# A selective-scan layer on eight cores: y times w_out of six chunks moved from the last stage beside the last scans

### What is the reference?

```python
xz = x @ in_proj_w                        # 1024 -> 2*2048
xi, z = split(xz, 2)
xi = silu(causal_conv4(xi) + conv_b)      # = u
x_dbl = xi @ x_proj_w                     # dt (64), B (16), C (16)
dt = softplus(x_dbl[..., :64] @ dt_proj_w + dt_proj_b)
h = exp(dt * A) * h + (dt * u) * B        # scan over time, 16 states for each of 2048 channels
y = (sum_n h * C + u * D) * silu(z)
new_features = y @ out_proj_w             # 2048 -> 1024
fg = sigmoid(x @ fg_w + fg_b)
x = layernorm(x + fg * x + (1 - fg) * new_features)
p = max(softmax(x @ Wg + bg))
x = layernorm(x + (x @ We + be) * p)
```

### What was edited?

Six of the eight chunks' y @ w_out (NQ = 6) are computed in blocks 2 to 13 of the last half sequence, in 48 pieces of 16 matmuls, four pieces a block, with weights loaded in halves into the slots of the other projections; the results go through DRAM (nf_hbm, bf16), and the last stage subtracts them from x straight from SBUF. The casts of w_out come earlier, one per unit in units 1 to 32, and in another layout. Batches of silus are taken when four of a kind are held, or at states 7 and 14 when at least three are held. w_wg is loaded in the first stage; w_fg is loaded on GpSimd's queue right after the scans, w_out and w_we behind the second chunk's loads.

```diff
-NZ = 3
+NZ = 4
+NQ = 6
+OUTS = {2: (4, 4, 4, 4), 6: (6, 5, 5), 11: (6, 5, 5), 14: (8, 8)}
...
+        if NSEG * NDC - 14 <= g < NSEG * NDC - 2 and n in OUTS:
+            piece = (g - NSEG * NDC + 14) * len(OUTS) + list(OUTS).index(n)
+            put(("nf",) + divmod(piece, NMC), [base + n + k for k in range(len(OUTS[n]))],
+                OUTS[n])
...
             held.append(key)
-            if (sum(k[0] == "z" for k in held) == NZ or sum(k[0] == "cv" for k in held) == 3
-                    or key[0] == "cv" and key[2] == 31 or key[0] == "z" and key[2] == 31):
+            full = max(sum(k[0] == "z" for k in held), sum(k[0] == "cv" for k in held)) == 4
+            if full or key[2] == 31 or at % N in (7, 14) and len(held) >= 3:
                 BATCH[at] = held
                 held = []
 
-CASTW = {(NSEG - 1) * NDC * N + 16 + 3 * k: k for k in range(64)}
+LAST = (NSEG - 1) * NDC * N
+CASTW = {LAST + (1 + k if k < 32 else 40 + 4 * (k - 32)): k for k in range(64)}
...
+for k, key in enumerate(sorted(HALF)):
+    at = LAST + 26 if k < NW else HALF[sorted(HALF)[k - NW]] + 1
+    LOADN.setdefault(at, []).append((k,) + key)
+for q in range(NQ):
+    for half in range(2):
+        at = HALF[q - 1, NMC - 1, half] + 1 if q else LAST + 20
+        LOADY.setdefault(at, []).append((q, half))
...
             for kind, it, j in STEPS:
                 if kind == "L":
-                    if it >= 2:
-                        e.wait_ge(s_cm, RING["G", it - 2, NMC - 1] + 1)
                     wait(e, s_out[it % 4], 16 * (it // 4))
-                    if it == 0:
-                        load_half(0, NDC, 0, s_wo[0])
-                    (load y of the chunk into ybuf)
                     (load x of the chunk into Lb)
-                    if it == 0:
-                        load_half(16384, NMC, 0, s_wf[0])
-                        load_half(0, NDC, 1, s_wo[1])
-                        load_half(16384, NMC, 1, s_wf[1])
-                        (load w_wg, load w_we)
+                    wait(e, s_gate, 8 * (it - 1))
+                    if it < NQ:
+                        e.dma_start(out=ybuf[par][:, 0:NMC * CS],
+                                    in_=nf_hbm[it, :, :]).then_inc(s_yl[par], 16)
+                    else:
+                        (load y of the chunk into ybuf)
+                    if it == 1:
+                        (load w_we, load w_out)
...
+            def project_y(q, mc, done, todo):
+                turn = TURN["nf", q, mc]
+                if done == 0:
+                    bank(turn)
+                for m in range(done, done + todo):
+                    half, k = m // 8, 2 * (q * NMC + mc) + m // 8
+                    if m % 8 == 0:
+                        e.wait_ge(s_wsl[k % NW], 16 * ((len(SLICES) + k) // NW + 1))
+                        e.wait_ge(s_yh[half], 16 * (q + 1))
+                    mm = e.matmul(psG[turn % 2][:, :],
+                                  wsl[k % NW][:, m % 8 * 128:(m % 8 + 1) * 128],
+                                  xb[:, m * CS:(m + 1) * CS],
+                                  start=(m == 0), stop=(m == NDC - 1))
...
             for kind, it, j in STEPS:
                 if kind == "F":          (TensorE)
+                    if it >= NQ:
                         (16 matmuls of y with w_out)
                     (8 matmuls of x with w_fg)
...
-                if i - 6 in CASTW:
-                    cast_wf(CASTW[i - 6])
+                if i - 5 in CASTW:
+                    cast_wf(CASTW[i - 5])
...
                 if kind == "F":          (VectorE)
                     t = t1[j % 2]
-                    e.scalar_tensor_tensor(t[:, :], psR[r % 4][:, :], -1.0, L[:, one],
-                                           ALU.mult, ALU.add).then_inc(s_cd, 1)
-                    e.wait_ge(s_cd, FREE[r][1])
+                    if it < NQ:
+                        if j == 0:
+                            e.wait_ge(s_yl[it % 2], 16 * (it // 2 + 1))
+                        own.mark(e.tensor_tensor(t[:, :], L[:, one],
+                                                 ybuf[it % 2][:, one], ALU.subtract))
+                        own.settle()
+                    else:
+                        (as before)
...
             (GpSimd, at its end)
+            after_scan(e)
+            for h in range(2):
+                (load half h of w_fg from wc_hbm).then_inc(s_wf[h], 16)
```

More of the change, by code:

```diff
@@ L153 @@
     LOADC.setdefault(at, []).append(k)
+HALF, LOADN, LOADY, STOREN = {}, {}, {}, {}
+for unit, work in PLAN.items():
+    for kind, q, mc, done, todo in work:
+        if kind == "nf":
+            for half in range(2):
+                if done < 8 * half + 8 <= done + todo:
+                    HALF[q, mc, half] = unit
+            if done + todo == 16:
+                STOREN.setdefault(unit + 4, []).append((q, mc))
+for k, key in enumerate(sorted(HALF)):
+    at = LAST + 26 if k < NW else HALF[sorted(HALF)[k - NW]] + 1
+    LOADN.setdefault(at, []).append((k,) + key)
+for q in range(NQ):
+    for half in range(2):
+        at = HALF[q - 1, NMC - 1, half] + 1 if q else LAST + 20
+        LOADY.setdefault(at, []).append((q, half))
 LOADU = {}
@@ L226 @@
                          "E": (("E", 0),)}.get(kind, ()):
+        if name == "N" and it < NQ:
+            continue
         RING[name, it, j] = len(FREE)
@@ L274, in build_nc @@
     wc_hbm = nc.dram_tensor("wc_hbm", [128, 32 * 1024], BF16, kind="Internal").ap()
+    nf_hbm = nc.dram_tensor("nf_hbm", [max(NQ, 1), 128, NMC * CS], BF16, kind="Internal").ap()
     ident_hbm = nc.dram_tensor("ident_hbm", [128, 128], BF16, kind="Internal").ap()
@@ L313, in w_out_ap @@
         def w_out_ap(dc, mc):
-            return warena[:, dc * 1024 + mc * 128:dc * 1024 + (mc + 1) * 128]
+            return warena[:, mc * 2048 + dc * 128:mc * 2048 + (dc + 1) * 128]
         def w_fg_ap(kc, mc):
@@ L333, in build_nc @@
         dlo = sb("dlo", [128, NDC], BF16, sa)
+        wgst = sb("wgst", [128, NMC * 8], F32, sa)
         cwhi = sb("cwhi", [128, NDC * 4], BF16, sa)
@@ L390, in build_nc @@
         bpc = sb("bpc", [128, 4], F32, sc_)
-        wgst = sb("wgst", [128, NMC * 8], F32, sc_)
         psR = [ps(f"psR{i}", [128, CS], sc_) for i in range(4)]
@@ L460, in build_nc @@
         s_wfs = [sem(f"s_wfs{i}") for i in range(4)]
-        s_wo = [sem("s_wo0"), sem("s_wo1")]
+        s_wo = sem("s_wo")
         s_wf = [sem("s_wf0"), sem("s_wf1")]
@@ L465, in build_nc @@
         s_k = sem("s_k")
+        s_yh = [sem("s_yh0"), sem("s_yh1")]
+        s_nfh = sem("s_nfh")
+        s_nfo = [sem(f"s_nfo{i}") for i in range(4)]
         s_yl = [sem("s_yl0"), sem("s_yl1")]
@@ L501, in after_first @@
             e.wait_ge(s_aexp, 1)
+            e.wait_ge(s_k, 1)
             for k in range(2):
@@ L514, in after_scan @@
                 e.wait_ge(s_wfs[k], 16 * 16)
+                wait(e, s_nfo[k], 16 * NQ * NMC // 4)
         def sp_program(e):
@@ L568, in sp_program @@
             e.dma_start(out=wstage[0][64:65, :], in_=dt_b.unsqueeze(0)).then_inc(s_wdt, 16)
+            e.dma_start(out=ap3(wgst, 0, [[NMC * 8, 128], [8, NMC], [1, 8]]),
+                        in_=RawAP(w_wg.tensor, w_wg.offset,
+                                  [[8, 128], [128 * 8, NMC], [1, 8]])).then_inc(s_wg, 16)
             for it in range(NPRO):
@@ L672, in load_ur, with rows_of @@
                             ).then_inc(s_ur[m % 4], 16)
+            def rows_of(k):
+                return (k % 16, k // 16) if k < 32 else divmod(k, 2)
             def load_wf(k):
-                r, h = divmod(k, 2)
+                r, h = rows_of(k)
                 src = w_out if r < 16 else w_fg if r < 24 else w_we
@@ L684, in store_wf @@
             def store_wf(k):
+                r, h = rows_of(k)
+                to = (RawAP(wc_hbm.tensor, wc_hbm.offset + 4 * h * 2048 + r * 128,
+                            [[32 * 1024, 128], [2048, 4], [1, 128]]) if k < 32
+                      else wc_hbm[:, k * 512:(k + 1) * 512])
                 e.wait_ge(s_wfc, k + 1)
-                e.dma_start(out=wc_hbm[:, k * 512:(k + 1) * 512],
-                            in_=xb[:, k % 4 * 512:(k % 4 + 1) * 512]
-                            ).then_inc(s_wfs[k % 4], 16)
+                e.dma_start(out=to, in_=uc[k % 4][:, :]).then_inc(s_wfs[k % 4], 16)
@@ new lines, in load_wo @@
+            def load_wo(k, q, mc, half):
+                if k < NW:
+                    e.wait_ge(s_gmm, TURN["z", NSEG - 1, 31] + 1)
+                elif k % 2 == NW % 2:
+                    e.wait_ge(s_nfh, (k - NW) // 2 + 1)
+                else:
+                    e.wait_ge(s_gmm, TURN[("nf",) + divmod((k - NW) // 2, NMC)] + 1)
+                if q == 0 and mc % 4 == 0 and half == 0:
+                    for j in range(4):
+                        e.wait_ge(s_wfs[j], 16 * (4 if mc == 0 else 8))
+                e.dma_start(out=wsl[k % NW][:, :],
+                            in_=wc_hbm[:, mc * 2048 + half * 1024:
```

(112 more changed lines are left out.)

### What did one profiled run look like?

One profiled execution on the slowest core, in us unless ns is written; L12 is line 12 of the kernel. 1 busy time (PEld: TensorE's weight loads), 2 busy tenths in 40 slices (PEclk: granted clock), 3 DMA queues, 4 the chain that ended last, 5 costly groups with the idle time before them and its releaser, 6 DMA issues.

```text
span 3569.4 us, 56849 instructions; the slowest of 8 cores (3551.9 to 3569.4 us)
## 1 busy us (share of the span) xinstructions
PE 2716.4 (76%) x16992; PEld 1378.5 (39%) x16992; DVE 2993.1 (84%) x1924; ACT 2354.9 (66%) x3091; POOL 2380.3 (67%) x1131
## 2 busy tenths in 40 slices
PE   6857887777778777777787777766666649999995
PEld 2323444443334444434444443333333324444442
DVE  4878999889889988998999889999999914566666
ACT  5477887777778877777888778676666414444442
POOL 1158998888889988888899889899999900000000
PEclk9969999988789988969999898787788779999998
DMA  9631221131312111222121121122222062222201
GB/s 254 217 89 52 68 59 50 53 90 46 85 51 69 56 55 61 78 69 61 56 71 55 49 88 45 42 70 86 71 73 69 16 192 95 72 71 71 72 24 71
DMA packets 191480, 269.55 MB, mean 76 GB/s; under 512 B 19889, under 2 KB 112081, under 8 KB 190993
## 3 DMA queue, kind: packets, MB, share of 16 engines
q1 hardware_dynamic: 187314, 253.08, 23.0%
q0 software_dynamic: 3872, 12.83, 1.2%
HBM read 177.74 MB, written 88.11 MB: 74 GB/s over the span
## 4 chain that ended last, share of the span: by engine, by line
PE 30%; DVE 27%; issue 25%; ACT 11%; DMA 3%; SPq 1%; DVEq 1%; POOL 0%; ACTq 0%; POOLq 0%
DVE hb L1486 22%; PE psR L1008 6%; PE psb L924 5%; PE psG L860 4%; ACT da L1250 3%; PE psY L940 3%; PE psR L1046 3%; PE psR L1016 3%; PE psS L990 2%; ACT L1250 1%; DMA wstage<-w_in 1%; DVE cacc L1404 1%; PE psG L877 1%; DMA xst<-x_fm 1%; ACT uc L1226 1%
## 5 line engine op out<-in xcount | busy, mean ns | idle before, releaser
L1648 POOL TENSOR_TENSOR prod<-hb,warena 128x1024 bf16<-128x1024 bf16 x960 | 2071.6, 2184 | 286.4 <-DVE hb L1486 260.4
L1250 ACT ACTIVATE da<-dt,acol 128x1024 f32<-128x1024 f32 x1024 | 1170.2, 1149 | 571.2 <-DVE hb L1486 564.7
L1486 DVE TENSOR_TENSOR_SCAN hb<-da,psb 128x1024 bf16<-128x1024 f32 x512 | 1129.0, 2266 | 102.4 <-PE psb L924 91.5
L1486 DVE TENSOR_TENSOR_SCAN hb<-da,hstate,psb 128x1024 bf16<-128x1024 f32 x512 | 1156.3, 2325 | 52.1 <-PE psb L924 45.0
L924 PE MATMUL psb<-warena,dut 128*128 128x128 bf16 x8192 | 722.3, 239 | 357.1 <-DVE hb L1486 351.6
L924 PEld LDWEIGHTS psb<-warena,dut 128*128 128x128 bf16 x8192 | 576.0, 107 | 778.5 <-issue 728.7
L940 PE MATMUL psY<-prod,ident 128*128 128x512 bf16 x2048 | 702.1, 429 | 36.6 <-DVE ybf L1458 30.5
L860 PE MATMUL psG<-xb,wsl 128*128 128x512 bf16 x1536 | 426.7, 403 | 116.8 <-ACT dt L1146 61.1
L860 PEld LDWEIGHTS psG<-xb,wsl 128*128 128x128 bf16 x1536 | 152.6, 102 | 334.7 <-issue 189.1
L1008 PE MATMUL psR<-ybufc,warena 128*128 128x512 bf16 x1024 | 236.8, 385 | 44.7 <-DVE warena L1507 44.7
L877 PE MATMUL psG<-xip,csl 128*128 128x512 bf16 x768 | 204.6, 390 | 28.4 <-ACT dt L1146 21.0
(11 more groups left out here) (125 smaller groups left out, 2691.5 us busy)
## 6 DMA issues: line engine op xcount, KB each, us to landing
wsl<-w_hbm SPq DMA_DIRECT2D x96, 256.0 KB, 2.6
wstage<-w_in SPq DMA_DIRECT2D x16, 1024.0 KB, 9.6
usb<-u_hbm SPq DMA_DIRECT2D x64, 256.0 KB, 2.9
zsb<-z_hbm SPq DMA_DIRECT2D x64, 256.0 KB, 3.9
y_hbm<-ybf SPq DMA_DIRECT2D x64, 256.0 KB, 3.2
ybufc<-y_hbm SPq DMA_DIRECT2D x8, 2048.0 KB, 10.1
Lb<-x_fm SPq DMA_DIRECT2D x8, 2048.0 KB, 15.0
out_fm<-Lb SPq DMA_DIRECT2D x8, 2048.0 KB, 7.4
```

The costliest lines, as they stand in the source:

```text
L1250: e.activation(out=da[i % NDA][:, :], in_=dt32[g % 2][:, :], func=AF.Exp, scale=acol[:, dc * 16 + n:dc * 16 + n + 1]).then_inc(s_da, 1)
L1486: e.tensor_tensor_scan(hb[Q % 2][:, (n % GN) * SH:(n % GN + 1) * SH], da[i % NDA][:, :], psb[i % 2][:, :], hstate[:, col:col + 1] if sh el ...
L1648: e.tensor_tensor(prod[i % NPR][:, :], hb[(i // GN) % 2][:, n % GN * SH:(n % GN + 1) * SH], warena[:, 16384 + n * SH:16384 + (n + 1) * SH] ...
```

### How long did it take before?

| | before |
|---|---|
| median of 3 runs | 3596.54 us (3570.07 to 3649.23) |
| the profiled execution's own time | 3570.99 us |
| its span in the profile, slowest core | 3569.4 us |
| spans of the eight cores | 3551.9 to 3569.4 us |
| mean granted clock of TensorE | 0.882 to 0.887 |
| busy PE / DVE / ACT / POOL | 2716.4 / 2993.1 / 2354.9 / 2380.3 us |

### What was predicted before the run?

VectorE was taken to bound the scans, TensorE the last stage. From the profiled 3571 us, 90 + 25 - 12 + 35 = 138 us less gave about 3435 us, range 3375 to 3500.

### What happened to the run time?

The kernel now needs 5.5% less time.

| | before | changed |
|---|---|---|
| median | 3622.89 us (3570.07 to 3659.32, 4 runs) | 3388.07 us (3377.56 to 3462.24, 4 runs) |
| ratio to before | | 0.9445, 95% interval 0.9353 to 0.9538: faster |
| span of the profiled execution, slowest core | as above | 3384.8 us |
| spans of the eight cores | as above | 3361.7 to 3384.8 us |
| mean granted clock of TensorE | as above | 0.907 to 0.915 |

A forecast was written before the change was run, and what follows sets the result against it.

The forecast's parts named there:

- products that leave the last stage: Last stage: 768 of 1024 products of y with w_out leave, 178 us of TensorE; half expected as gain, 90 us.
- start of the last stage: Start of the last stage: TensorE's 44.7 us wait for loads shrinks to about 20, a gain of 25 us.
- loss beside the last scans: Last half sequence: 32 more casts in the first 33 states, on top of the spreading of C, lose 12 us.
- silus, three half sequences: First three half sequences: most silus fall on states 5 and 7, some on 14; 35 us less.
- one poor stretch of 90 us: Window 630:720: VectorE falls to 77.51 us busy; by the plan silus fall on states 9 and 11 there.
- the crowded casts: First 33 states beside the last scans: 32 more casts on top of the spreading of C, 12 us of loss.

### Why the prediction came out right, and which terms were off

The forecast was 3435 us (3375 to 3500) and faster; measured were 3388 us. Both places of the gain were right, and one term was far too small. The 138 us of the forecast came out as 185:

| term | forecast | measured |
|---|---|---|
| products that leave the last stage | -90 | -75.7 |
| start of the last stage | -25 | -20.5 |
| loss beside the last scans | +12 | +6.5 |
| silus, three half sequences | -35 | -95.2 |

The main cause is two gains of about 95 us each, in separate stages: batches of silus no longer stand in ScalarE's queue ahead of the takes (its emptyings of PSUM banks) that TensorE and then the scans wait for (95 us; VectorE's waits before the scans fell from 153 to 60 us), and the last stage lost TensorE's work and part of its start (96 us). Putting the old rule for silus back alone costs 88 of the 95 us that the first three half sequences gained, and leaves the rest of the gain as it was (3475.7 us against 3571.0 us before). That the sum still fell into the range, near its lower end, is in part luck: the range was wide enough for one term that was 60 us short and two that were 19 us too large.

- The step: silus fall on good states more often, 35 us. The size failed: it was 95 us. The position was the right reason, shown three ways: 51 batches, 48 of them at states 5 and 7, gave 1905 us for the three half sequences, 36 batches at drifting states 1986 us, the old 51 2019 us; and with the old batches but dt*u taken by ScalarE ahead of a batch at state 11, the blocks with such batches fell from 43.9 and 43.7 us to 39.5 and 37.7. For states 2 and 9 the order is read from the waits and was not changed by a run. The prediction shows no working for the 35 us; they are about what VectorE's busy time lacks in one poor stretch of 90 us against a full one (12.2 us), three times. Two blocks with a batch at 11 lie in that stretch, and those with one at 9 lie before it, other than the prediction has it. A count block by block would have come nearer: in the first half sequence before, the six blocks with a batch at 2, 9 or 11 stood 3.5 to 7.1 us above the 36.8 us of those at 5 and 7, 36.6 us together, an estimate of 110 us over three. The forecast also passed over batches at state 2, where ScalarE takes the next dt a unit later: blocks of 43.7 us.
- The Trainium skill ("Perfetto Trace Analysis", Optimization Strategy) says that a gap repeating on the engine that should be saturated can mean too few buffers in SBUF or PSUM. The trace agrees as far as it goes: 5.51 us on VectorE for a wait of TensorE's on one of two psG banks; the cure here was another order with the same two banks, and more banks were not tried.
- The Trainium skill ("ScalarE: Activation LUTs", Rules for kernel authors) advises to group activations by table set. Here 36 groups at drifting states (1986 us for the three half sequences) were slower than 51 at good ones (1905 us), though faster than 51 at the old ones (2019 us): the number of groups alone doesn't put these three in order.
- The step: y times w_out of six chunks, 178 us of TensorE's time, leaves the last stage, and half, 90 us, is gained because VectorE becomes the bound. It was 76 us, and the reason was half wrong: TensorE did stop being the bound, but VectorE did not become it. A chunk fell from 77.7 us, filled by TensorE, to 65 to 68 us in the first three, of which VectorE works only 41 to 49. The order of hand-offs sets part of it: with ScalarE's copy of the normalized values put behind the next sigmoid, and no work changed, chunks took 61 to 62 us; what holds these stays open. With four of the six chunks' products put back, the stage grew by 41 us, 10.3 a chunk. That the whole was near half of 178 us is a mix that the prediction did not have: the first chunk, with no earlier chunk's work beside it, gave 23 us, and the others some 10 each.
- The step: the start of the last stage gains 25 us. TensorE's wait for its first operands went from 44.7 to 24.2 us, 20.5. It now waits for the load of x and its cast by ScalarE.
- The step: the products cost the scans nothing, the crowded casts 12 us. Beside the products that were moved to the last half sequence VectorE stayed at 89.89 of 90 us, and blocks 3 to 13 of the last half sequence took 37.7 to 37.8 us each. With the products of only two chunks beside it, the stage was no shorter (627.3 us against 623.1). The last half sequence lost 6.5 us, and block 2 alone is 6.5 us longer (44.2 us, 37.7 before). There casts of w_out wait for their loads in ScalarE's queue, the take of dt stands behind them, and TensorE waits for its bank. That is the mechanism of the silus once more, read from the trace alone:

```profile
PE psG L981 <- ACT dt L1243: 5.0, 1, 5.0
...
DVE hb L1594 <- PE psb L1020: 3.6, 2, 3.3
ACT uc L1232 <- DMA xst<-w_out: 3.1, 2, 2.6
```

These are waits of the changed kernel in that block (total us, times, longest).

### What carries over to other kernels?

Where one engine empties another's PSUM banks in a fixed order, look up where its long side jobs stand in that queue: a batch of 5 us right behind a take was nearly free here (blocks of 36.8 to 38.1 us), and one right ahead of a take cost 3.5 to 7 us a block. Price such a term from all the waits of the engine that should be full, block by block against the state of the batch, instead of from one stretch. When work leaves the engine that bounds a stage, expect the rest of its order, made for the old bound, to take back part of the gain: 178 us of products left and 76 us came of it until an order was changed too.

### What did the runs show of the hardware that was not expected?

One wait of TensorE cost more than its length. Windows of the kernel before around a wait of 5.90 us for ScalarE (granted clock in the third column from the end):

```profile
1326.90:1333.40 6.50, 0.62 (x6) 0.13 (x4) 3.91 (x2) 6.46 (x10) 6.50 (x4) 0.71 0.30 102
1333.40:1336.60 3.20, 3.18 (x14) 1.74 (x15) 0.28 (x1) 2.22 (x3) 0.98 (x1) 0.52 0.02 5
1336.60:1341.00 4.40, 4.40 (x33) 2.36 (x31) 4.40 (x3) 1.77 (x4) 2.13 (x1) 1.00 0.00 2
```

In the first TensorE works 0.62 of 6.5 us. In the 3.2 us after it the clock is near the lower of its two levels, 0.52, and four matmuls take 1.87 us instead of 1.03; then it is full again. In the last stage the chunks of the changed kernel, in which TensorE waits, run at a granted clock of 0.89 to 0.90, where it was 1.00.

In the timelines shown, a switch of ScalarE's table took its 1.28 us and nothing more: where the batch stands behind the takes, the activation before the load ended at 1307.84 us, the load ran from 1307.86 to 1309.14, and the next activation started at 1309.15. The Trainium skill ("ScalarE: Activation LUTs", What ACT_TABLE_LOAD costs) gives about 1283 ns for the load, as here, and about as much again for a drain, which these timelines don't show.
